# A graph-attention kernel: all units of one edge product in one block ahead of the sorted tiles

**Profiler page.** The page is one execution under the profiler, slowest core; times in us unless marked ns, Lnnn a source line. Parts: engine busy times, 40 slices in busy tenths (PEclk is TensorE's granted clock), DMA queues, the critical chain, the costliest instruction groups (busy, mean ns, idle before and its releaser), DMA issues.

```text
span 363.5 us, 5200 instructions
## 1 busy us (share of the span) xinstructions
PE 331.7 (91%) x1670; PEld 271.7 (75%) x1670; DVE 261.3 (72%) x355; ACT 201.6 (55%) x376; POOL 206.5 (57%) x259
## 2 busy tenths in 40 slices
PE   0699999979999999796899999998989999999994
PEld 0578988858888877575687888876867778788883
DVE  4799689559735359753476776789898969965496
ACT  3855364251121178464487877785777756555541
POOL 3910796000048218714799999999545209995570
PEclk9999999989999999998899999998999999999998
DMA  7864314531331235611134333333000003477554
GB/s 282 309 227 177 115 60 173 174 115 60 115 117 61 112 116 166 203 37 58 60 117 143 147 115 117 117 117 103 14 0 3 1 2 130 173 275 264 197 177 115
DMA packets 15043, 46.04 MB, mean 127 GB/s; under 512 B 1638, under 2 KB 1770, under 8 KB 15018
## 3 DMA queue, kind: packets, MB, share of 16 engines
q1 hardware_dynamic: 14682, 45.16, 35.2%
q0 software_dynamic: 336, 0.55, 0.4%
HBM read 44.65 MB, written 1.05 MB: 126 GB/s over the span
## 4 chain that ended last, share of the span: by engine, by line
PE 80%; DVE 10%; ACT 3%; POOL 2%; issue 2%; DMA 1%; SPq 0%; ACTq 0%
PE psum L1004 52%; PE psum L1204 18%; PE psum L1194 4%; DVE psum L725 3%; PE psum L1100 2%; PE psum L1288 2%; POOL w_lo L338 1%; DVE table L721 1%; DMA pairs<-in_x 1%; DVE scratch L837 1%; DVE scratch L820 1%; ACT w_hi L416 1%; DVE scratch L825 1%; PE psum L1259 1%; PE psum L998 1%
## 5 line engine op out<-in xcount | busy, mean ns | idle before, releaser
L725 DVE SCALAR_TENSOR_TENSOR psum<-psum,wa_row 128x1024 f32<-128x1024 f32 (+1 forms) x82 | 99.7, 1221 | 53.0 <-PE psum L1204 37.5
L1204 PE MATMUL psum<-table,hotT 128*128 x300 | 91.6, 428 | 2.0 <-DVE psum L725 1.8
L365 POOL TENSOR_SCALAR scratch<-iota_win,bucketed 128x64 f32<-128x64 f32 x75 | 33.6, 448 | 78.7 <-ACT bucketed L473 44.6
L416 ACT CAST w_hi<-w_raw 128x1024 fp32r<-128x1024 f32 x52 | 53.8, 1048 | 34.9 <-PE psum L1004 33.9
L338 POOL TENSOR_TENSOR w_lo<-w_raw,w_hi 128x1024 fp32r<-128x1024 f32 x21 | 53.9, 2570 | 24.9 <-ACT w_hi L416 24.9
L1004 PE MATMUL psum<-w_hi,nfT_hi 128*128 128x512 f32 x176 | 58.3, 405 | 7.5 <-POOL w_lo L338 4.8
L1204 PEld LDWEIGHTS psum<-table,hotT 128*128 128x128 f32 x300 | 53.3, 195 | 13.4 <-issue 4.2
L1004 PE MATMUL psum<-w_lo,nfT_hi 128*128 128x512 f32 x176 | 56.7, 396 | 0.0
L1004 PE MATMUL psum<-w_hi,nfT_lo 128*128 128x512 f32 x156 | 50.6, 397 | 0.0
L1004 PEld LDWEIGHTS psum<-w_hi,nfT_hi 128*128 128x128 f32 x176 | 32.9, 191 | 16.6 <-POOL w_lo L338 6.5
L553 ACT CAST hotT<-psum 64x256 fp32r<-64x256 f32 x75 | 27.3, 365 | 31.9 <-PE psum L1194 31.3
(11 more groups left out here) (197 smaller groups left out, 461.8 us busy)
## 6 DMA issues: line engine op xcount, KB each, us to landing
w_raw<-in_L_gnn_W_oo SPq DMA_DIRECT2D x16, 512.0 KB, 4.3
w_raw<-in_L_gnn_W_ho SPq DMA_DIRECT2D x16, 512.0 KB, 3.2
w_raw<-in_L_gnn_W_hh SPq DMA_DIRECT2D x16, 512.0 KB, 3.7
w_raw<-in_L_gnn_W_hn SPq DMA_DIRECT2D x16, 512.0 KB, 3.2
w_raw<-in_L_gnn_W_on SPq DMA_DIRECT2D x16, 512.0 KB, 3.3
pairs<-in_x SPq DMA_DIRECT2D x2, 512.0 KB, 3.8
w_raw<-in_x SPq DMA_DIRECT2D x2, 512.0 KB, 4.0
wa_row<-in_L_gnn_W_a POOLq DMA_DIRECT2D x1, 512.0 KB, 4.9
```

Source lines behind the costliest of these rows:

```text
L365: ts(added[:, q, 1, :], iota_win[:, :], bucketed[:, 1, t:t + 1], None, ALU.is_equal)
L416: nc.scalar.copy(slot_of(n)[0], w_raw[:, n % RAW, :]).then_inc(hi_ready, 1)
L725: return nc.vector.scalar_tensor_tensor(out=z, in0=z, scalar=0.0, in1=w, op0=ALU.max, op1=ALU.mult, accum_out=to)
L1204: ins = nc.tensor.matmul(pz[b][:, h * BANK:(h + 1) * BANK], hotT[:, b, a, :], win_rows[:, h * BANK:][:, bass.ds(at, BANK)], start=(a == DS ...
```

**Old kernel.**

| what | value |
|---|---|
| time, median of 3 | 365.39 us (362.0 to 366.66) |
| the profiled execution | 365.27 us, its span 363.5 us |
| granted TensorE clock, mean of the span | 0.978 |
| PE busy | 331.7 us (91%) |
| DVE busy | 261.3 us (72%), of which the weighted sums, 1221 ns each, 99.7 us |
| ACT busy | 201.6 us (55%) |
| POOL busy | 206.5 us (57%) |
| PE busy from 160 to 180 us | 15.60 of 20 us, granted clock 0.83 |
| PE busy from 200 to 240 us | 40 of 40 us, granted clock 1.00 |

**Reference program.**

```python
h = jnp.maximum(_layernorm(x, axis=-1), 0.0)
x = x + _L0_gnn_ref(h, ...)

def _L0_gnn_ref(n_f, W_hh, b_hh, W_oo, b_oo, W_ho, b_ho, W_a, b_a, W_hn, b_hn, W_on, b_on, edge_src, edge_dst):
    NH, NO = (64, 192)
    N = NH + NO
    E_HH, E_OO, E_HO = (128, 640, 256)
    ...
    feat = jnp.concatenate([n_f[edge_src], n_f[edge_dst]], axis=1)
    e_hh = jax.nn.relu(feat[:E_HH] @ W_hh + b_hh)
    e_oo = jax.nn.relu(feat[E_HH:E_HH + E_OO] @ W_oo + b_oo)
    e_ho = jax.nn.relu(feat[E_HH + E_OO:] @ W_ho + b_ho)
    e_f = jnp.concatenate([e_hh, e_oo, e_ho], axis=0)
    logit = (e_f @ W_a + b_a)[:, 0]
    m = jax.lax.stop_gradient(jax.ops.segment_max(logit, edge_dst, num_segments=N))
    ex = jnp.exp(logit - m[edge_dst])
    den = jax.ops.segment_sum(ex, edge_dst, num_segments=N)
    alpha = ex / den[edge_dst]
    z_f = jax.ops.segment_sum(alpha[:, None] * n_f[edge_src], edge_dst, num_segments=N)
    nf2 = jnp.concatenate([n_f, z_f], axis=1)
    h_new = jax.nn.relu(nf2[:NH] @ W_hn + b_hn)
    o_new = jax.nn.relu(nf2[NH:] @ W_on + b_on)
    return jnp.concatenate([h_new, o_new], axis=0)
```

**Patch.** All 32 hh units run in one block ahead of tile 0. The first half's sums go to bank 6, which the tile transposes use afterwards, the second half's to bank 7, so the second half doesn't wait until the first has been read; the first tile's transposes come after unit 24. Of the 16 hh low parts the even ones stay on POOL and the odd ones go to DVE, ahead of its tile loop, as do the two half sums. On DVE the reciprocal of the oo counts (`oo_inverse`) moves up, ahead of the last `HO_D` low parts and two of the table low parts. The hh softmax steps come in tiles 1 to 14, and the splits of the seven `FILL` chunks every sixth tile instead of every third.

```diff
--- before.py
+++ after.py
@@ -147,6 +147,7 @@
         p_block = psum2(4)
         p_tr = [psum[0:WIN, 6, 2 * P * b:2 * P * (b + 1)] for b in range(2)]
         p_hh = psum[:, 7, :]
+        p_hh_half = [psum[:, 6, :], p_hh]
         p_bucketed = psum[:, 7, :]
 
         def z_tile(b, t):
@@ -211,7 +212,7 @@
 
         def by_pool(n):
             s, c = n // KC * KC, n % KC
-            return c in {HO_D: (1, 3, 5, 7), HH: range(KC), HH + KC: range(KC), FILL: range(KC),
+            return c in {HO_D: (1, 3, 5, 7), HH: (0, 2, 4, 6), HH + KC: (0, 2, 4, 6), FILL: range(KC),
                          FILL + KC: (0, 1, 2, 3, 4, 6, 7), ON_Z: (1, 3, 5, 7), HN_Z: (1, 3, 5)}.get(s, ())
 
         def low_taken(n):
@@ -221,13 +222,9 @@
 
 
 
-        HH_UNITS, HH_FIRST = 4 * KC, 6
-
-        def hh_at(u):
-            return 3 * (u - HH_FIRST) // 2 + 1
-
-        hh_end = hh_at(HH_UNITS - 1)
-        hh_scatter_at = (hh_end + 5, hh_end + 13)
+
+        HH_UNITS, HH_TURN = 4 * KC, 3 * KC
+        hh_scatter_at = (3, 9)
 
         block = ctx.enter_context(nc.Block())
 
@@ -369,10 +366,9 @@
             for t in range(RING):
                 hots(t)
             low_parts(HO_D)
-            for n in range(HH, HH + 4):
-                low_part(n)
-            low_after = {RING + 1 + 2 * i: HH + 4 + i for i in range(2 * KC - 4)}
-            low_after.update({RING + 25 + 3 * i: FILL + i for i in range(MORE)})
+            low_parts(HH)
+            low_parts(HH + KC)
+            low_after = {RING + 5 + 6 * i: FILL + i for i in range(MORE)}
             for t in range(RING, ST):
                 hots(t)
                 if t in low_after:
@@ -542,7 +538,10 @@
                 high_part(n)
             win_high(1, 1)
             high_part(HH + 4)
+            high_part(HH + 5)
             win_high(1, 0)
+            for n in range(HH + 6, HH + 2 * KC):
+                high_part(n)
 
             def transposed(t):
                 b = t % 2
@@ -559,10 +558,7 @@
                 nc.scalar.activation(added[:, q, 0, :], added[:, q, 1, :], ACT.Copy,
                                      scale=logit[:, q:q + 1]).then_inc(scaled_ready, 1)
 
-
-            high_at = {1 + 2 * i: HH + 5 + i for i in range(2 * KC - 5)}
-            high_at.update({22 + 3 * i: FILL + i for i in range(MORE)})
-            assert all(t > hh_at(2 * (n - MORE - HH) + 1) for t, n in high_at.items() if 2 * (n - MORE - HH) >= HH_FIRST)
+            high_at = {5 + 6 * i: FILL + i for i in range(MORE)}
             transposed(0)
             for t in range(ST):
                 if t + 1 < ST:
@@ -571,21 +567,21 @@
                     scaled(t - 1)
                 if t in high_at:
                     high_part(high_at[t])
-                if t == hh_end + 3:
+                if t == 1:
                     act.wait_ge(hh_summed, 1)
                     nc.scalar.activation(few_scaled[:, 0, 0, :], hh_hot[:, SRC, :].bitcast(F32), ACT.Copy,
                                          scale=few_logit[:, 0:1]).then_inc(hh_hi, 1)
-                if t in (hh_end + 9, hh_end + 12):
-                    if t == hh_end + 9:
+                if t in (7, 13):
+                    if t == 7:
                         act.wait_ge(chunk_used, FILL)
-                    part, q = ((nfT_hi, slice(0, 4, 3)), (nfT_lo, slice(1, 3)))[t == hh_end + 12]
+                    part, q = ((nfT_hi, slice(0, 4, 3)), (nfT_lo, slice(1, 3)))[t == 13]
                     nc.scalar.copy(packed[:, :, q, :],
                                    part[:, 0:KC, 0:P].rearrange("p k (q n) -> p k q n", q=2).bitcast(F32)).then_inc(packed_ready, 1)
                 if t - 1 in hh_scatter_at:
                     c = hh_scatter_at.index(t - 1)
                     act.wait_ge(hh_scattered, c + 1)
                     hh_counts_out(c)
-                if t == hh_end + 16:
+                if t == 15:
                     nc.scalar.activation(small[:, 6, 0:1], small[:, 7, 0:1], ACT.Exp)
             scaled(ST - 1)
             act.wait_ge(scatter_done, ST)
@@ -893,28 +889,35 @@
             few_scaled_low(4)
             few_scaled_low(5)
             oo_read()
+            oo_inverse()
             low_part(HO_D + 4)
             win_low(0, 0, 4)
             win_low(0, 1, 6)
             low_part(HO_D + 6)
-            oo_inverse()
             oo_means()
+            low_part(HH + 1)
+            low_part(HH + 3)
             win_low(1, 1, 8)
+            low_part(HH + 5)
             win_low(1, 0, 10)
-
-            hh_half_end = [hh_at(HH_UNITS // 2 - 1), hh_at(HH_UNITS - 1)]
+            for n in range(HH + 7, HH + 13, 2):
+                low_part(n)
+
+            def hh_half_sum(h):
+                cols = slice(h * BANK, (h + 1) * BANK)
+                dve.wait_ge(chunk_used, HH + (h + 1) * KC)
+                weighted_sum(p_hh_half[h], wa_row[:, cols], few_logit[:, FEW + h:FEW + h + 1]).then_inc(hh_halves, 1)
+
+            hh_half_sum(0)
+            low_part(HH + 13)
+            low_part(HH + 15)
+            hh_half_sum(1)
+            dve.wait_ge(hh_halves, 2)
+            nc.vector.tensor_tensor(few_logit[:, 0:1], few_logit[:, FEW:FEW + 1], few_logit[:, FEW + 1:FEW + 2],
+                                    ALU.add).then_inc(hh_summed, 1)
             hh_means = [hh_mean_steps(c) for c in range(NT)]
             for t in range(ST):
-                if t - 2 in hh_half_end:
-                    h = hh_half_end.index(t - 2)
-                    cols = slice(h * BANK, (h + 1) * BANK)
-                    dve.wait_ge(chunk_used, HH + (h + 1) * KC)
-                    weighted_sum(p_hh, wa_row[:, cols], few_logit[:, FEW + h:FEW + h + 1]).then_inc(hh_halves, 1)
-                    if h:
-                        dve.wait_ge(hh_halves, 2)
-                        nc.vector.tensor_tensor(few_logit[:, 0:1], few_logit[:, FEW:FEW + 1], few_logit[:, FEW + 1:FEW + 2],
-                                                ALU.add).then_inc(hh_summed, 1)
-                if t == hh_end + 4:
+                if t == 2:
                     dve.wait_ge(hh_hi, 1)
                     nc.vector.scalar_tensor_tensor(out=few_scaled[:, 0, 1, :], in0=hh_hot[:, SRC, :].bitcast(F32),
                                                    scalar=few_logit[:, 0:1], in1=few_scaled[:, 0, 0, :].bitcast(F32),
@@ -1163,15 +1166,12 @@
                 n = HH + u // 2
                 if u % 2 == 0:
                     pe.wait_ge(*low_taken(n))
+                to = p_hh_half[half]
                 if k == 0:
-                    if half:
-                        pe.wait_ge(hh_halves, 1)
-                    else:
-                        pe.wait_ge(tb_lo, 10)
-                    mm(p_hh, pick[:, 0, B_HH:B_HH + 1].broadcast_to([P, P]), bias_hl[:, half * BANK:(half + 1) * BANK], start=True)
+                    mm(to, pick[:, 0, B_HH:B_HH + 1].broadcast_to([P, P]), bias_hl[:, half * BANK:(half + 1) * BANK], start=True)
                 cols = slice(u % 2 * BANK, (u % 2 + 1) * BANK)
                 for left, w_low in ((edgeT_hi, 0), (edgeT_hi, 1), (edgeT_lo, 0)):
-                    ins = mm(p_hh, left[:, k, :], slot_of(n)[w_low][:, cols])
+                    ins = mm(to, left[:, k, :], slot_of(n)[w_low][:, cols])
                 if u % 2:
                     ins.then_inc(chunk_used, 1)
 
@@ -1212,15 +1212,16 @@
                 mm(sums, added[:, q, :, :].rearrange("p i n -> p (i n)"), src_hot[:, q, :]).then_inc(scatter_done, 1)
 
             pe.wait_ge(tb_lo, 10)
-            transposes(0)
-            for u in range(HH_FIRST):
+            for u in range(HH_UNITS):
                 hh_unit(u)
+                if u == HH_TURN:
+                    pe.wait_ge(hh_halves, 1)
+                    transposes(0)
             pe.wait_ge(tb_lo, 12)
             for b in (4, 5):
                 for i in range(BANK // P):
                     mm(psum[:, b, i * P:(i + 1) * P], zeros_r[:, :], zeros_r[:, :], start=(i == 0))
             pe.wait_ge(route_ready, 1)
-            unit_after = {hh_at(u): u for u in range(HH_FIRST, HH_UNITS)}
             routes = {}
             for t in range(ST):
                 if t % 4 == 0:
@@ -1229,8 +1230,6 @@
                 if t + 1 < ST:
                     transposes(t + 1)
                 gather(t, *routes[t])
-                if t in unit_after:
-                    hh_unit(unit_after[t])
                 if t in hh_scatter_at:
                     c = hh_scatter_at.index(t)
                     pe.wait_ge(hh_scaled, 1)
```

**After the run.** Change in run time: +2.0%.

The changed kernel took 371.56 us (median of 4 runs, 370.83 to 373.0) against 365.11 us for the kernel before (median of 4, 362.0 to 366.66). The two medians are 6.5 us apart, a quotient of 1.018; the ratio on record is 1.0195, with a 95% interval of 1.016 to 1.023, which makes it 7.1 us. It became slower, by 6.5 to 7 us; whether by more than 2% the interval leaves open. The span of the profiled execution grew from 363.5 to 369.1 us.

The account below looks back on a forecast made before the run. TensorE was taken to set the time around the change: 135 us before, 130 after. From 365.4 us, less 5 and 0.9 for an earlier block start, plus 1 for stalls, came 360.5 us, range 356 to 366.

Parts of the forecast that it names:

- step 1: Start of the hh block: taking the oo reciprocal earlier on VectorE, into an idle gap, may start it 0.9 us sooner.
- Step 4: Tiles after the change: 75 without units at 1.46 us, 109.5 us, plus about 2.5 us for VectorE's hh means.
- Step 5: Tiles of the kernel before: ten starved ones 28 us, thirty fed about 54, the last 35 about 53; 135 us.
- Step 2: Low parts for the hh block: POOL at 2.67 us makes every second one, VectorE at 1.27 us the others.
- Step 3: Inside the hh block: TensorE should be fed, needing 1.4 us per two-unit chunk, with seven slots of lead.
- Step 6: The tail after the tiles: should only shift, with its engines as busy as before.
- The way to the other side: Block starves at 2 us a chunk (10 us more), tiles show hh means (3 more): about 373 us; over 2% slower: 0.07.

**Why the prediction was wrong.**

The prediction was 360.5 us, 5 us faster, with a range of 356 to 366; the kernel took 371.56 us, 6.5 us slower by the medians (7.1 by the ratio of 1.0195).

**The main cause.** The block costs more ahead of the tiles than was forecast, and the tiles give back less, because the units had covered other work there. Three ratios to the kernel before put sizes on it. Sharing the hh low parts between VectorE and POOL, with the units left in the tiles, gave 0.9918: 3.0 us faster. The block with its schedule, but with the window table's low parts ahead of the two hh low parts on VectorE, gave 1.0046: 4.7 us slower than that. The order that the change has gave 1.0195: 5.4 us more. The first cost is in the main the overlap in the tiles that was given up: between the profiled executions of these two kernels the first tile's sum came 19.6 us later (26 units at 0.70 us are 18.2), and the stretch from the first to the last tile's sum shrank by only 13.6 us. The second cost is the start of the block, which came late and at a lower granted clock. No run has the block with the side work of the tiles placed otherwise, so whether it would lose under every schedule is open.

Against the forecast, two terms failed: the first tile's sum came 4.7 us later than the prediction's terms make it (step 1), and the tiles shrank by 17.3 us where 23 had been forecast, 135 to 112 (steps 4 and 5).

**Step 1, the start of the block: failed, and in the wrong direction.** The prediction had the block start 0.9 us earlier, as the oo reciprocal had moved into an idle gap. Its first matmul started 2.9 us later, at 153.30 us and not 150.44. The reciprocal's move did pay, and more than forecast: with the window table put first, the block started at 147.62 us, 2.8 us earlier than before. But in the change two hh low parts stand on VectorE ahead of the window table that opens the block, and the prediction names no term for them. At its own 1.27 us for a low part they would be 2.5 us; they took 3.31 and 3.36 us, because POOL made its own low parts at that time, and moving them behind the table made the block start 5.7 us earlier. TensorE idled 6.8 us, and in the window from 150 to 160 us, behind the idle stretch, its granted clock was 0.66, a mix of its two levels 1.2 and 2.4 GHz; the first two units took 1.28 us each and not 0.70, about 1.7 us in all with the bias and the third. With the table first, TensorE had no such gap, the clock was 1.00 and the kernel took 366.78 us. By the prediction's terms the first tile's sum (VectorE's weighted sum of tile 0) would be at 175.4 us (157.15 - 0.9 + 18.2 + 1); it came at 180.11. The start (3.8 us) and the clock (1.7), less the 1 us allowed for stalls, make up nearly all of that.

**Step 2, VectorE and POOL side by side: the assumption behind it failed.** The prediction took 2.67 us on POOL and 1.27 on VectorE as if both ran at once. The traces show them taking turns: VectorE's low part began at 144.14 us, POOL's ran until 146.4, and VectorE's ended at 147.45, about 1.1 us after POOL's end. In step, a pair takes 3.4 us, over the 2.8 us that TensorE needs for two chunks. With all low parts on VectorE and POOL idle they took 1.2 us each, with transfers no slower. This agrees with the Trainium skill, SBUF — State Buffer, section "Who interferes with whom": a VectorE instruction with two inputs in SBUF contends with a GpSimd instruction that reads SBUF, for a pair of ports that is locked and not shared out; with at most one SBUF input, outside the 2-port perf modes, it does not contend. The table's low parts, which have one input in PSUM, indeed took 1.23 us each, the first two of them (from 150.77 us) while POOL made a low part.

**Step 3, the block is fed: right as it was measured, but by luck.** From 160 to 180 us TensorE was 100% busy, and 32 units took about 24.8 us (153.3 to 178.1), which is 0.70 us each, the biases and the 1.7 us of the lower clock. The late start hid the slow supply, which step 2 had wrong: when the block started 5.7 us earlier it took 26.8 us and not 24.8, at a granted clock of 1.00 from 150 to 160 us, with waits for low parts and for a transfer of 6.05 us in it.

**Step 4, the tiles: right in direction, mis-sized by 8 us.** The prediction took 112 us for 75 tiles (1.46 us each and 2.5 for the hh means); the stretch was 120.45 us. Quiet tiles kept 1.46. The work beside them was the term that failed. Leaving out the eight hh mean steps on VectorE shortened the stretch by 6.0 us, where 2.5 had been taken, and the same edit in the kernel before by 3.9. Leaving out ScalarE's seven copies of FILL chunks shortened it by 3.4 us, for which the sum had no term. In the kernel before most of them ran in tiles with units, where TensorE was 100% busy (200 to 240 us); that they cost nothing there is argued, not measured. 74 intervals of 1.46 us with 6.0 and 3.4 make 117.4; the last 3 us have no run of their own. The rest of ScalarE's work in the early tiles is a candidate: one of its two copies of 1.04 us (at 192.63 us) and a table load of 1.28 us (at 210.15) stand on the chain.

**Step 5, the kernel before: nearly right.** The prediction took 135 us for its tiles, with a starved beginning; 137.8 were measured. The starvation was real, and reducing it inside the tiles, by giving half of the hh low parts to VectorE, gave a gain: tiles 0 to 10 fell from 25.8 to 22.1 us and the kernel took 361.91 us. So the block was not needed for that.

**Step 6, the tail only shifts: right.** From the last tile's sum to the end it took 68.57 us before and 68.54 after.

The way to the other side that the prediction named, a starved block and hh means in full, was put at 373 us, near the measured 371.56, but only half of it is what happened. The means did cost about what it said, 2.5 and 3 us more (measured 6.0). The 10 us of starvation in the block did not come: what was lost there was lost ahead of the block, in the late start.

**What to carry to other kernels.**

Work that is interleaved with a loop bound by another engine may not be paid at its own price. Here a unit of 0.70 us came at about 0.54 us in a tile (5.45 us for three tiles with two units, less three quiet tiles of 1.46, halved), and it covered side work on VectorE and ScalarE as well. Before taking such work out, list every side operation that it covers, and price each as exposed. Before putting an operation ahead of the one that opens a critical stage, ask what runs beside it: take its time from rows where the same neighbour is busy. The idle stretch of 6.8 us in front of the TensorE block cost twice here, once as time and once, about 1.7 us, at the lower clock that followed.

**What the runs showed of the hardware.**

A short operation on VectorE with two inputs in SBUF can lose the most, as it waits for a long one on POOL: the last operation of the oo means, 128x512, took 0.76 us with POOL idle and 2.77 us beside POOL's low parts. In the kernel before the same operation had taken 2.78 us, beside the same low parts, so the row had looked like its own price.

With all 16 hh low parts on VectorE the kernel took 366.89 us, with eight on each engine and the window table first 366.78: no gain from the second engine is to be seen. The two kernels differ in order too. With one engine the block started 2.2 us later (149.79 and 147.62 us) but took 24.7 us and not 26.8, although its granted clock from 150 to 160 us was 0.83 and not 1.00. All low parts on VectorE with the table first was not run, and it may be faster than both.
